# A two-layer network with experts: block products for layer 2 one batch earlier, weight bounds as sums of squares on ScalarE

**Trace summary.** How to read it: one execution, slowest core, us unless ns; L and a number is a source line. 1 busy time by engine, 2 the same in 40 slices (tenths; PEclk the granted TensorE clock), 3 DMA queues, 4 the chain that set the end, 5 groups by cost and what they waited for, 6 DMA issues and landing times.

```text
span 1206.8 us, 26214 instructions
## 1 busy us (share of the span) xinstructions
PE 1200.5 (99%) x10280; PEld 1007.5 (83%) x10280; DVE 1063.2 (88%) x1401; ACT 767.4 (64%) x1027; POOL 4.5 (0%) x12
## 2 busy tenths in 40 slices
PE   9999999999999999999999999999999999999998
PEld 4456667778888888888888888888888888888887
DVE  7898888788989988899988989889899888999886
ACT  4666556576766667566765756767666675667653
POOL 0000000000000000000000000000000000000000
PEclk9999999999999999999999999999999999999999
DMA  7325522112131121211212022120301212012201
GB/s 312 107 70 222 219 83 71 36 36 71 36 106 36 35 70 50 90 35 35 71 68 70 35 72 67 35 70 35 104 35 35 70 44 95 35 35 70 71 36 36
DMA packets 38669, 87.66 MB, mean 73 GB/s; under 512 B 5856, under 2 KB 6112, under 8 KB 35680
## 3 DMA queue, kind: packets, MB, share of 16 engines
q1 hardware_dynamic: 37328, 78.41, 18.9%
q0 software_dynamic: 1152, 8.39, 1.9%
q10 hardware_dynamic: 144, 0.26, 0.1%
HBM read 70.27 MB, written 16.78 MB: 72 GB/s over the span
## 4 chain that ended last, share of the span: by engine, by line
PE 87%; DVE 3%; issue 1%; ACT 1%; DVEq 0%; ACTq 0%
PE banks L1677 14%; PE banks L1679 14%; PE banks L1678 14%; PE q_ps L1677 8%; PE q_ps L1679 8%; PE q_ps L1678 8%; PE out_ps L1679 7%; PE out_ps L1677 7%; PE out_ps L1678 7%; DVE h_ring L956 1%; ACT u L765 0%; DVE u L1269 0%; DVE w_sums L956 0%; DVE x_max L942 0%; DVE u L1157 0%
## 5 line engine op out<-in xcount | busy, mean ns | idle before, releaser
L1677 PE MATMUL banks<-x_hi,w_hi 128*128 128x256 f16 (+1 forms) x1704 | 467.0, 274 | 0.5 <-DVE u L1256 0.2
L1679 PE MATMUL banks<-x_hi,w_lo 128*128 128x256 f16 (+1 forms) x1704 | 467.0, 274 | 0.0
L1678 PE MATMUL banks<-x_lo,w_hi 128*128 128x256 f16 (+1 forms) x1704 | 467.0, 274 | 0.0
L956 DVE SCALAR_TENSOR_TENSOR h_ring<-u,scale,h_ring 128x1536 f16<-128x1536 f32 (+2 forms) x121 | 253.7, 2098 | 24.8 <-ACT h_ring L613 19.6
L733 ACT ACTIVATE kept<-banks 128x512 f32<-128x512 f32 x180 | 106.1, 589 | 165.0 <-PE banks L1679 165.0
L1677 PEld LDWEIGHTS banks<-x_hi,w_hi 128*128 128x128 f16 x1704 | 166.7, 98 | 29.8 <-ACT kept L733 1.0
L1678 PEld LDWEIGHTS banks<-x_lo,w_hi 128*128 128x128 f16 x1704 | 166.7, 98 | 27.1 <-issue 0.3
L1679 PEld LDWEIGHTS banks<-x_hi,w_lo 128*128 128x128 f16 x1704 | 166.7, 98 | 21.8
L765 ACT ACTIVATE u<-u,b_sb,undo 128x512 f32<-128x512 f32 x120 | 91.1, 806 | 101.2 <-DVE u L1269 101.2
L1677 PE MATMUL q_ps<-h_ring,w_hi 128*128 128x256 f16 (+1 forms) x504 | 144.2, 286 | 0.1
L1678 PE MATMUL q_ps<-h_ring,w_hi 128*128 128x256 f16 (+1 forms) x504 | 144.2, 286 | 0.0
(11 more groups left out here) (194 smaller groups left out, 2076.9 us busy)
## 6 DMA issues: line engine op xcount, KB each, us to landing
out_dram<-x_raw SPq DMA_DIRECT2D x62, 256.0 KB, 2.3
x_raw<-x_dram SPq DMA_DIRECT2D x60, 256.0 KB, 4.0
t_sum<-w2o_dram SPq DMA_DIRECT2D x26, 512.0 KB, 3.7
t_sum<-we_dram SPq DMA_DIRECT2D x26, 512.0 KB, 4.4
w_sums<-we_dram POOLq DMA_DIRECT2D x8, 1024.0 KB, 5.1
h_ring<-w_dram SPq DMA_DIRECT2D x5, 1024.0 KB, 8.9
e_raw<-we_dram SPq DMA_DIRECT2D x3, 1024.0 KB, 4.9
h_ring<-first_dram SPq DMA_DIRECT2D x2, 1024.0 KB, 5.8
```

What stands on the lines that cost most here:

```text
L956: return nc.vector.scalar_tensor_tensor(to, of, s, hi, ALU.mult, ALU.subtract)
L1677: nc.tensor.matmul(ps, hi, v_hi, start=start, stop=False, skip_group_check=True)
L1678: nc.tensor.matmul(ps, hi, v_lo, start=False, stop=False, skip_group_check=True)
L1679: return nc.tensor.matmul(ps, lo, v_hi, start=False, stop=stop, skip_group_check=True)
```

**Timings so far.**

| what | value |
|---|---|
| time, median of 3 | 1208.23 us (1208.21 to 1208.39) |
| span of the profiled execution | 1206.8 us |
| TensorE matmul busy | 1200.5 us (99%) |
| VectorE busy | 1063.2 us (88%) |
| ScalarE busy | 767.4 us (64%) |
| GpSimd busy | 4.5 us |
| TensorE clock granted | 9 tenths or more in all 40 slices |

**Reference program.**

```python
# x: (16, 512, 512), itok: (16,) in 0..7; W1: (512, 2048), W2: (2048, 384), We: (8, 2048, 128), float32
h = gelu(einsum('bni,ih->bnh', x, W1) + b1, approximate=False)
shared_x = einsum('bnh,ho->bno', h, W2) + b2
expert_x = einsum('bnh,bhp->bnp', h, We[itok]) + be[itok][:, None, :]
return x + concatenate([shared_x, expert_x], axis=-1)
```

**Patch.** Batch 1's layer 2 takes the two-tile block form, and batch 2's the full form (PLAIN 2 to 1, FULL 3 to 2), so `batch`, which served batches 1 and 2, becomes `second_batch` for batch 1 alone. The bounds of W2 and of the experts are no longer VectorE's maxima of absolute values but square roots of sums of squares, which ScalarE takes with an accumulating Square; the root halves the exponent on VectorE. All eight experts are staged in a buffer of their own, from early on, instead of in the space of W2's sums. W1's groups 2 and 3 are summed in place, where they were first loaded, in batch 0, rather than loaded again in batch 1. The warming matmuls are 44 of 128 columns instead of 22 of 256.

```diff
-PLAIN = 2
-FULL = 3
-WARM = 22
+PLAIN = 1
+FULL = 2
+WARM = 44
+HALF_EXP = 63.5 * (1 << 23)
+S_ORDER = (2, 3, 0, 1)
...
-        s_sum = place(1, 1)
+        def s_sum(d):
+            return w1_raw(d) if d >= 2 else place(1, 1)
...
 # SyncE
-            sp.wait_ge(w1_lo_done, 3)
+            sp.wait_ge(s_lo_done, s_order[2] + 1)
             for k in range(KC):
                 load_x(1, 1, k)
             reload_w1(0)
             reload_w1(1)
             load_expert(1, 1, D)
-            reload_w1(2)
+            reload_w2(0)
             store(0, 0, 0)
             store(0, 0, 1)
             reload_x(2, 0, 0)
-            reload_w1(3)
+            reload_w2(1)
...
 # GpSimd
-            pool.wait_ge(w2_lo_done, D)
-            pool.wait_ge(e_loaded, 64)
+            pool.wait_ge(e_loaded, 32)
             for e in range(E):
                 if e > 1:
-                    pool.wait_ge(all_e_max_done, e - 1)
-                nc.gpsimd.dma_start(all_e_raw(e), we[e]).then_inc(all_e_loaded[e % 2], 16)
+                    pool.wait_ge(all_e_squared, e - 1)
+                nc.gpsimd.dma_start(e_stage[:, e % 2], we[e]).then_inc(all_e_loaded[e % 2], 16)
...
 # ScalarE
+            def square(to, of, junk):
+                with nc.allow_low_precision("a bound on the largest element"):
+                    return nc.scalar.activation(junk, of, ACT.Square, accum_out=to)
+            def w2_square(d):
+                act.wait_ge(w2_loaded[d], 16)
+                if d > 0:
+                    act.wait_ge(w2_squared, d)
+                square(w2_squares[:, d:d + 1], w2_raw(d), squares(C * SHARED)).then_inc(w2_squared, 1)
+            def all_e_square(e):
+                act.wait_ge(all_e_loaded[e % 2], 16 * (e // 2) + 16)
+                square(all_e_squares[:, e:e + 1], e_stage[:, e % 2], e_stage[:, e % 2]).then_inc(all_e_squared, 1)
...
 # ScalarE, batch 0: w2_square(0..3) among first_gelu(2, c), then s_split(2); e_square(0) and s_split(3)
 # among and after first_gelu(3, c); all_e_square(0..2) before batch 1
+            def second_batch(b, par):
+                keep(b, 0, 0)
+                h_split(b - 1, 1 - par, 3)
+                w2_split(3)
+                e_split(0, 3)
+                keep(b, 0, 1)
+                all_e_square(3)
+                keep(b, 0, 2)
+                s_split(1)
+                e_square(1)
+                gelus(b, par, 0)
+                w2_s_split(0)
+                last_gelus(b, par, 0)
...
 # later: all_e_square(4), (5) and w2_s_split(1) in group 1, all_e_square(6), (7) in group 2
-            batch(1, 1, sums=True)
-            batch(2, 0, w2_s=True)
+            second_batch(1, 1)
+            full_batch(2, 0)
...
 # VectorE
+            def root(of, step, base):
+                nc.vector.tensor_scalar(e_exps[:, :], of.bitcast(I32), EXP_MASK, None, ALU.bitwise_and).then_inc(step, 1)
+                dve.wait_ge(step, base + 1)
+                nc.vector.tensor_scalar(e_exps[:, :], e_exps[:, :], 0.5, HALF_EXP, ALU.mult, ALU.add).then_inc(step, 1)
+                dve.wait_ge(step, base + 2)
+                return e_exps[:, :]
...
             h_split(0, 0, 0)
-            for d in range(D):
-                w2_top(d)
+            add_s(2)
             h_split(0, 1, 0)
+            add_s(3)
             w2_scales()
-            add_t(1, 1, (0,))
+            s_split(2)
             w2_split(0)
-            e_top(0)
             w2_split(1)
             e_scales(0, 0)
             e_split(0, 0)
             e_split(0, 1)
             x_top(1, 1, 1)
-            add_t(1, 1, (1,))
+            s_split(3)
+            add_t(1, 1)
             w1_split(0, 0, 3)
             add_s(0)
...
 # TensorE
                     if i == P6:
-                        pe.wait_ge(s_lo_done, d + 1)
+                        pe.wait_ge(s_lo_done, max(s_order[n] for n in range(d + 1)) + 1)
...
+                    if d == 2 and i == P7 and isinstance(b, int) and b == PLAIN:
+                        pe.wait_ge(all_e_squared, E)
+                        pe.wait_ge(e_scaled, b + 1)
+                        total(all_e_tops, all_e_squares[:, :]).then_inc(all_e_all_done, 1)
...
-                        pe.wait_ge(w2_max_done, D)
-                        total(w2_tops, w_max[:, D:2 * D]).then_inc(w2_all_done, 1)
+                        pe.wait_ge(w2_squared, D)
+                        total(w2_tops, w2_squares[:, :]).then_inc(w2_all_done, 1)
```

More of the change, by code:

```diff
@@ L119, in build @@
         be_sb = sb("be_sb", [P, 2], F32)
-        ones = sb("ones", [P, N // 2], BF16)
-        gelu_warm = sb("gelu_warm", [P, 1], F32)
-        w_max = sb("w_max", [P, 2 * D + 1], BF16)
+        ones = sb("ones", [P, P], BF16)
+        w_max = sb("w_max", [P, D], BF16)
+        all_squares = sb("all_squares", [P, D + 2 + E], BF16)
+        w2_squares, e_squares, all_e_squares = all_squares[:, :D], all_squares[:, D:D + 2], all_squares[:, D + 2:]
+        e_stage = sb("e_stage", [P, 2, HID], F32)
         first_x_max = sb("first_x_max", [P, KC], BF16)
         x_max = sb("x_max", [P, 2], BF16)
[L128 to L140, removed]
+        all_exps = sb("all_exps", [P, 4], I32)
+        exps, w_exps, e_exps = all_exps[:, 0:2], all_exps[:, 2:3], all_exps[:, 3:4]
+        singles = sb("singles", [P, 10], F32)
+        (gelu_warm, all_e_top, all_e_scale, h_slope, h_base, w1_top_all, first_top, w2_top_all, w2_scale, e_scale
+         ) = (singles[:, n:n + 1] for n in range(10))
         w1_scale = sb("w1_scale", [P, D], F32)
         w1_inv = sb("w1_inv", [P, D], F32)
-        w2_scale = sb("w2_scale", [P, 1], F32)
-        e_scale = sb("e_scale", [P, 1], F32)
         out_inv = sb("out_inv", [P, 2], F32)
@@ L171, in build @@
         w2_reloaded = sem("w2_reloaded")
+        s_order = {d: n for n, d in enumerate(S_ORDER)}
         w2_loaded = [sem(f"w2_loaded{d}") for d in range(D)]
@@ L188, in build @@
         w1_all_done = sem("w1_all_done")
-        w2_max_done = sem("w2_max_done")
+        w2_squared = sem("w2_squared")
         w2_all_done = sem("w2_all_done")
-        e_max_done = sem("e_max_done")
+        e_squared = sem("e_squared")
         e_all_done = sem("e_all_done")
-        all_e_max_done = sem("all_e_max_done")
+        all_e_squared = sem("all_e_squared")
         all_e_all_done = sem("all_e_all_done")
@@ L310, in s1_place, with squares @@
             return t[:, d:d + n, 0:2, 2 * P:3 * P]
-        def all_e_raw(e):
-            raw = w2_sums[:, :, :, :, :, :].rearrange("p a d k j c -> p (a d k j c)").bitcast(F32)
-            return raw[:, (e % 2) * HID:(e % 2 + 1) * HID]
+        def squares(n):
+            return w1_lo[:, 0, 3:].rearrange("p a k j c -> p (a k j c)").bitcast(BF16)[:, :n]
         def x_block(par, kh, nh):
@@ L455, in reload_w1 @@
                 if d > 0:
-                    sp.wait_ge(s_lo_done, d)
-                sp.dma_start(s_sum, w1[d]).then_inc(w1_reloaded, 16)
+                    sp.wait_ge(s_lo_done, s_order[d])
+                sp.dma_start(s_sum(d), w1[d]).then_inc(w1_reloaded, 16)
             def reload_w2(half):
                 if half == 0:
-                    sp.wait_ge(x_lo_done, 2 * OPS)
+                    sp.wait_ge(x_lo_done, P4 + 1)
                 else:
@@ L581, in w1_split, with e_square @@
                     act.wait_ge(w1_reloaded, 16)
-                raw = w1_raw(d) if d > 0 else s_sum
+                raw = w1_raw(d) if d > 0 else s_sum(0)
                 nc.scalar.activation(flat(w1_hi, d, a, n), raw[:, a * BLOCK:(a + n) * BLOCK], ACT.Copy,
                                      scale=w1_scale[:, d:d + 1]).then_inc(w1_hi_done, 1)
+            def square(to, of, junk):
[6 more added lines that the diff above has]
+                square(w2_squares[:, d:d + 1], w2_raw(d), squares(C * SHARED)).then_inc(w2_squared, 1)
+            def e_square(b):
+                act.wait_ge(e_loaded, 32 * (b + 1))
+                if b == 0:
+                    act.wait_ge(w2_squared, D)
+                    junk = squares(HID)
+                else:
+                    act.wait_ge(w2_lo_done, 2)
+                    junk = w2_sums[:, 0].rearrange("p d k j c -> p (d k j c)").bitcast(BF16)[:, :HID]
+                square(e_squares[:, b:b + 1], e_raw[:, :, :].rearrange("p d n -> p (d n)"), junk).then_inc(e_squared, 1)
+            def all_e_square(e):
+                act.wait_ge(all_e_loaded[e % 2], 16 * (e // 2) + 16)
+                square(all_e_squares[:, e:e + 1], e_stage[:, e % 2], e_stage[:, e % 2]).then_inc(all_e_squared, 1)
             def s_split(d):
-                act.wait_ge(s_added, 4 * d + 4)
+                act.wait_ge(s_added, 4 * s_order[d] + 4)
+                if d == 0:
+                    act.wait_ge(e_squared, 1)
                 act.wait_ge(first_l1_done, C * d + C)
-                nc.scalar.activation(flat(w1_hi, d, 3, 4), s_sum, ACT.Copy,
+                nc.scalar.activation(flat(w1_hi, d, 3, 4), s_sum(d), ACT.Copy,
```

(141 more changed lines are left out.)

50 lines of the change are left out of this document (12 added, 38 removed).

**Effect.** Slower: a run takes 2.4% more time than it did.

The changed kernel takes 1237.3 us (four runs, 1234.7 to 1240.1) against 1208.3 us: 2.4% slower, ratio 1.0241, 95% interval 1.0226 to 1.0256. The profiled execution took 1234.7 us and has a span of 1233.0 us, 26.2 us above the span before; it was the fastest of the four, so the traces show 26.2 of the 29.0 us.

A forecast was written before the change was run, and what follows sets the result against it. TensorE was taken to bound the kernel where the change acts, so only less matrix work or a new wait counts: 1208.2 - 3.6 - 0.3 (cheaper short products) + 0.3 (short wait) = 1204.6 us, range 1202.8 to 1207.0.

The forecast's parts named there:

- Fewer units of layer 2: TensorE, batches 1 and 2: one full layer 2 replaces one plain, saving 3.6 us, plus 0.3 for cheaper short products.
- The rest moves work off the path: VectorE loses some 14 reductions of 2.28 us; W1's groups 2 and 3 sums in batch 0 cost about 10, return about 9.
- a short wait of 0.3 us: Term added to the forecast sum for TensorE waiting: +0.3 us.
- ScalarE has room to spare: Batch 1: ScalarE, 62% busy in that stretch, takes VectorE's 14 or so lost reductions as squares with room to spare.
- The late start of batch 1: Batch 1's start: later loads slip x's reduction and weight sums 1 to 3 us, nearly absorbed; 5 or more gives 1210 us.
- The range: Whole kernel: 1202.8 to 1207.0 us around 1204.6; faster by over 0.2% 0.77, within 0.2% 0.15, slower 0.08.

**Why the prediction was wrong.**

**The main cause.** The change builds W2's block sums in batch 1, whose layer 2 they serve, and puts VectorE's and ScalarE's work on them ahead of the operations that free layer 1's PSUM banks, while the loads they need come late. The second half of W2 was issued 11 us after its space came free (113.57 to 124.75 us), behind two stores, and landed 9.4 us later; VectorE stood 10.4 us, ScalarE 13.2 us, and TensorE, with no bank to write, 8.9 us. Behind the first half and the square of batch 1's expert TensorE waited another 4.1 us. With the same loads and the same work, only these consumers placed later in the two queues, the kernel took 1219.3 us instead of 1237.3; with only the second half issued ahead of the stores, 1225.0 us. The kernel before takes 1208.3 us.

**Fewer units of layer 2 (four fewer in each of batches 1 and 2) save 3.6 to 3.9 us: borne out, as far as it can be read.** From batch 2's first sum on VectorE to batch 4's, where six of the eight units fall, the kernel after takes 149.0 us and the kernel before 152.0, 3.0 us less. How this splits over the two batches can't be read: it is 0.2 us from batch 2 to 3, with four of the units, and 2.9 us from batch 3 to 4, with two, since VectorE comes to these sums from other work at times. The other two units lie inside the disturbed stretch. No run isolates the saving.

**"The rest moves work off the path": this is the step that failed.** The prediction held that the moved sums and squares would cost no time but a short wait of 0.3 us. I compared what each engine has to do in a stretch with what it had, and did not follow the order in which it does it. From batch 1's first sum to batch 2's VectorE was busy 67.5 us before and 66.3 after, and ScalarE 44.3 and 62.4, so both had room; yet the stretch grew by 22.0 us (76.8 to 98.8), and VectorE's idle time in it from 9.2 to 32.6 us. The diff showed both parts of it: the second load of W2 behind two stores in SyncE's order, and the sums ahead of a group's last sum. In the kernel before, VectorE waited for the second half in its order just the same, but the load stood ahead of the stores in SyncE's order and landed in 4.8 us, with no other load or store under way.

**"ScalarE has room to spare": not enough by itself.** With the experts' squares cut to 64 columns the kernel took 1230.7 us, 6.6 us less than with them whole. The squares, some 2.0 us each, stand in ScalarE's order between operations that TensorE needs; but they also release the staging loads of the next experts, and with them short the load of batch 1's expert landed in 4.7 us instead of 7.6 and W2's first half in 7.7 instead of 9.4. How the 6.6 us divide between ScalarE's order and the DMA was not tested; TensorE's wait for ScalarE's copies did not shrink (6.7 us for 5.9). With the load ahead, the consumers later and the squares short, all together, the kernel took 1214.9 us and the stretch from batch 1's first sum to batch 2's went from 98.8 back to 78.7 us, against 76.8 in the kernel before, so these causes account for 20 of the 22 us; the last 1.9 us are not assigned.

**The late start of batch 1: named, and undersized.** I expected a slip of 1 to 3 us, nearly absorbed, and gave 1210 us as the price of a slip of 5 us or more. The first sum slipped by 4.8 us (79.62 to 84.38 us), as did the weight sums ahead of it (their split ends at 80.49 us, for 75.73), and TensorE waited 3.4 us there for the splits of x. The wait for the late load of x was not the reason: x's reduction slipped by only 1.1 us (58.11 to 59.22). The rest is VectorE's own work that now stands between it and x's scales: the 2.3 us split of group 3's sums and two more sums of x, 1.4 us; the scales come at 73.01 us for 68.25. With that split cut short on top of the three edits just named, the first sum came 2.8 us earlier, of which 0.7 us is a difference between the two executions that is there ahead of the split; batch 2's first sum came 1.1 us earlier and the kernel took 1213.8 us for 1214.9. So the cause of the late start is shown, and what it costs is not. The Strassen sums of group 3 can't simply go back to batch 1: layer 2 in block form writes its second ring there, in the space in which they were made before. That was argued from the code and not tried.

**What the DMA contention did.** The staging loads of the experts fall into the same time as the load of batch 1's expert and W2's first half: from 90 to 100 us the DMA engines were busy to a share of 0.86 at 315 GB/s, with three loads of 1 MB under way. The expert landed in 7.6 us and the half in 9.4, against 4.7 and 7.7 us where the staging load, in GpSimd's queue, had been issued 3.4 us earlier. The Trainium skill, "DMA: Bandwidth & Descriptors", section "Issuing engines are not separate DMA queues", has it that transfers begun by any engine run on the same 16 DMA engines and interleave; these landing times agree. It was not a cause of the large wait, which is for the second half: with the squares short, cutting the staging loads from 8.4 to 0.26 MB left 1230.4 us for 1230.7, and the second half landed 8.6 us after its issue for 8.2. What the meeting at the first half costs the changed kernel was not measured apart; TensorE's wait behind that half was 4.1 us with it and 2.3 us in the kernel with only the squares short.

**The range.** Its top, 1207.0 us, lay below the kernel before. It was drawn around a sum of small terms, and the one large possibility, an engine standing behind a load in its own order, was not among them.

**What to carry to other kernels.**

When work is moved a stage earlier, write down for each engine, in its own order, what each operation waits for, and look at what stands behind the ones that wait for a load: an average of 60% busy says nothing about it. A load shares its issuing queue's order too; a load that frees the pipeline doesn't belong behind a store that waits for the pipeline. Place the consumer of a load behind everything that frees a PSUM bank, and the load ahead of everything that waits for results.

**What the runs showed of the hardware.**

TensorE's clock falls when it idles in mid-kernel. Windows of the kernel after, around its longest wait (TensorE's busy time first, the granted clock third from the end):

```profile
130.00:135.00 5.00, 0.00 (x0) 0.00 (x0) 0.73 (x2) 0.00 (x0) 0.00 (x0) 0.77 0.50 200
135.00:140.00 5.00, 2.24 (x11) 1.63 (x12) 3.95 (x6) 2.86 (x3) 0.00 (x0) 0.50 0.15 56
140.00:145.00 5.00, 5.00 (x35) 3.93 (x34) 0.84 (x2) 5.00 (x6) 0.00 (x0) 0.71 0.66 184
145.00:150.00 5.00, 4.82 (x39) 3.45 (x37) 5.00 (x3) 5.00 (x8) 0.00 (x0) 1.00 0.08 23
```

After nearly 9 us without a matmul the granted clock was 0.50 from 135 to 140 us, the lower of the two levels, 1.2 GHz, and 0.71 on average over the next 5 us while TensorE was fully busy. In TensorE's timeline the 24 products of 256 columns from 137.76 to 142.86 us start 0.21 us apart, and those behind them 0.11 us:

```profile
142.43 0.42 PE L1643 MATMUL q_ps<-h_ring,w_sums 128*128 128x256 f16 x1
142.64 0.42 PE L1644 MATMUL q_ps<-h_ring,w_sums 128*128 128x256 f16 x1
...
143.01 0.27 PE L1643 MATMUL banks<-x_lo,w_hi 128*128 128x256 f16 x1
143.12 0.27 PE L1644 MATMUL banks<-x_hi,w_lo 128*128 128x256 f16 x1
```

At 0.109 us apart the 24 products would have taken 2.6 us instead of 5.1, so the wait cost about 2.5 us more than its own length. The Trainium skill, "TensorE: Matmul & The Clock Gate", section "What's actually happening", says that idling throttles the array to 1.2 GHz and activity releases it; the trace agrees. The mean granted clock of the four timed executions of the changed kernel was 0.989 to 0.994, and 0.996 to 0.999 in those of the one with the load ahead, the consumers later and the squares short.

The loop behind batch 4 is a little slower, though the diff changes no operation in it: 2.4 us from batch 4 to the end. The view of VectorE's waits from 440 to 1200 us of the kernel after has a line that the kernel before lacks, four gaps at the head of an iteration:

```profile
DVE x_lo L979 <- issue: 8.5, 4, 2.3
```

Batch 6's lag of 24.2 us grows to 26.2 us over the four iterations, some 0.5 us each (first sums of batch 6: 454.72 and 478.91 us; of batch 14: 1041.80 and 1067.98 us). In that gap VectorE waits for nothing that the profile shows. In the pages of the profile the packets of queue q14, instructions, went from 17 to 37, and the DMA views place them in the loop: from 545 to 1135 us the kernel after has 20, five in each iteration, and the kernel before, from 525 to 1115 us, none. The kernels of all six experiments have four such gaps too, 8.2 to 8.8 us in all. Whether the gaps are instruction fetches was not tested. The change also sets `dynamic_dma_scratch_size=1024` for the program, which the diff as cut doesn't show; no run put it back, so its share in this or in anything else is open.
